# Expert loop of a decoder layer: tiles of 256 rows instead of 384, two units per PSUM bank, and the down weights split on GpSimd

### Which function is being tuned?

```python
def _L0_ffn_ref(x, router_w, router_b, gate_w, up_w, down_w):   # x 16x256x256, F = 1024
    logits = jnp.einsum('bth,eh->bte', x, router_w) + router_b
    topv, topi = jax.lax.top_k(logits, 2)
    gates = jax.nn.softmax(topv, axis=-1)
    def body(acc, inputs):
        e, gw, uw, dw = inputs
        w = jnp.sum(gates * (topi == e), axis=-1)
        h = jax.nn.silu(jnp.einsum('bth,fh->btf', x, gw)) * jnp.einsum('bth,fh->btf', x, uw)
        y = jnp.einsum('btf,hf->bth', h, dw)
        return (acc + y * w[..., None], None)
...
x = _layernorm(x + _L0_ffn_ref(x, ...), axis=-1)
```

### What was edited?

Tiles have 256 rows, and there are 39 of them. Gate and up of two units lie side by side in one PSUM bank each, so silu, h, its split and the split of gate and up weights come four times a tile with twice the columns. The down projection makes three matmuls of 256 columns for each unit and 128 rows, with units outermost, and ScalarE alone applies the gate to its result. GpSimd makes both parts of the down weights, four quarters per tile; ScalarE and VectorE no longer do. Both halves of the turned rows share one bank.

```diff
-TM = 384
+TM = 256
 WDQ = 4
+MM = 2
+MP = FM // MM
 NTILE = (2 * B * N + NE * (TM - 1)) // TM
...
         @block.tensor
             def tile(st):
                 pe.wait_ge(x_split, st.s + 1)
-                for m in range(FM):
-                    if st.since(1) or m >= 2:
-                        pe.wait_ge(h_ready, st.s * FM + (m - 1))
-                    pe.wait_ge(gu_split, st.s * FM + (m + 1))
...
-                            nc.tensor.matmul(out[m % 2][:, 0:TM], hi, x_hi[:, k], start=(k == 0), stop=False)
...
+                for g in range(MP):
+                    if st.since(1) or g >= 2:
+                        pe.wait_ge(h_ready, st.s * MP + (g - 1))
+                    pe.wait_ge(gu_split, st.s * MP + (g + 1))
+                    for i, bank in enumerate((g_bank, u_bank)):
+                        for j in range(MM):
+                            out, m = bank[g % 2][:, j * TM:(j + 1) * TM], g * MM + j
+                            for k in range(KT):
+                                hi, lo = (a[:, i, k, m * P:(m + 1) * P] for a in (gu_hi, gu_lo))
+                                nc.tensor.matmul(out, hi, x_hi[:, k], start=(k == 0), stop=False)
+                                nc.tensor.matmul(out, hi, x_lo[:, k], start=False, stop=False)
+                                last = nc.tensor.matmul(out, lo, x_hi[:, k], start=False, stop=(k == KT - 1))
+                        last.then_inc(gu_filled, 1)
...
-                                last = nc.tensor.matmul(out[:], hi, wd[:, st.par, m].rearrange("p a n -> p (a n)"),
-                                                        start=(m == 0), stop=(m == FM - 1))
-                            else:
-                                nc.tensor.matmul(out[:, 0:C], lo, wd[:, st.par, m, 0], start=False, stop=False)
...
+                for g in range(MP):
+                    pe.wait_ge(h_split, st.s * MP + (g + 1))
+                    for m in range(g * MM, (g + 1) * MM):
+                        for t in range(TMT):
+                            hi, lo = (a[:, m, t * P:(t + 1) * P] for a in (h_hi, h_lo))
+                            out = y_bank[t][:, 0:C]
+                            nc.tensor.matmul(out, hi, wd[:, st.par, m, 0], start=(m == 0), stop=False)
+                            nc.tensor.matmul(out, hi, wd[:, st.par, m, 1], start=False, stop=False)
+                            last = nc.tensor.matmul(out, lo, wd[:, st.par, m, 0], start=False, stop=(m == FM - 1))
...
         @block.scalar
+                for g in range(MP):
+                    act.wait_ge(gu_filled, st.s * (2 * MP) + (2 * g + 1))
...
+                    nc.scalar.activation(silu[:, g % 2].rearrange("p m t -> p (m t)"), g_bank[g % 2][:], ACT.Silu
+                                         ).then_inc(silu_ready, 1)
                     if st.before(NTILE - 1):
+                        act.wait_ge(gu_filled, st.s * (2 * MP) + (2 * g + 2))
+                        gu_part(following(st), g)
+                    act.wait_ge(h_ready, st.s * MP + (g + 1))
+                    nc.scalar.copy(h_hi[:, g * MM:(g + 1) * MM], h[:, g % 2]).then_inc(h_high, 1)
...
-                    for q in range(WDQ):
-                        wd_part(following(st), q)
...
+                    nc.scalar.activation(y[:, st.par, t], y_bank[t][:, 0:C], ACT.Identity,
+                                         scale=gate[:, st.par, t:t + 1]).then_inc(y_ready, 1)
...
         @block.vector
+                    nc.vector.tensor_tensor(h[:, g % 2].rearrange("p m t -> p (m t)"), u_bank[g % 2][:],
+                                            silu[:, g % 2].rearrange("p m t -> p (m t)"), ALU.mult).then_inc(h_ready, 1)
                     if st.before(NTILE - 1):
+                        gu_part(following(st), g)
+                    dve.wait_ge(h_high, st.s * MP + (g + 1))
+                    nc.vector.tensor_tensor(h_lo[:, g * MM:(g + 1) * MM], h[:, g % 2], h_hi[:, g * MM:(g + 1) * MM],
+                                            ALU.subtract).then_inc(h_split, 1)
...
         @block.gpsimd
+            def split(st):
+
+                for q in range(WDQ):
+                    if q == 0:
+                        pool.wait_ge(wd_loaded, st.s * 16 + 16)
+                        if st.since(2):
+                            pool.wait_ge(y_ready, st.s * TMT - TMT)
+                        alone(pool)
+                    cut = slice(q * DM, (q + 1) * DM)
+                    chain.link(nc.gpsimd.tensor_copy(wd[:, st.par, cut, 0], wd_raw[:, cut]))
+                    nc.gpsimd.tensor_tensor(wd[:, st.par, cut, 1], wd_raw[:, cut], wd[:, st.par, cut, 0], ALU.subtract
+                                            ).then_inc(wd_split, 1)
+
             gates(Step(0, 0, 0, 0, 0))
+            split(Step(0, 0, 0, 0, 0))
 
             def step(st):
                 if st.before(NTILE - 1):
+                    split(following(st))
                     gates(following(st))
                 add(st)
```

More of the change, by code:

```diff
@@ L1200, in experts @@
         x_hi, x_lo = sb("x_hi", [P, KT, TM], fp32r), sb("x_lo", [P, KT, TM], fp32r)
-        silu = sb("silu", [P, 2, TM])
-        h = sb("h", [P, 2, TM])
+        silu = sb("silu", [P, 2, MM, TM])
+        h = sb("h", [P, 2, MM, TM])
         h_hi, h_lo = sb("h_hi", [P, FM, TM], fp32r), sb("h_lo", [P, FM, TM], fp32r)
-        cross = sb("cross", [P, 2, C])
         y = sb("y", [P, 2, TMT, C])
@@ L1220, in experts @@
         u_bank = [bank(f"u{i}") for i in range(2)]
-        y_bank = [bank(f"y{i}") for i in range(2)]
-        t_bank = [bank(f"t{i}") for i in range(2)]
+        y_bank = [bank(f"y{i}") for i in range(TMT)]
+        t_bank = bank("t")
         map_ready, first_padded, padded = sem("map_ready"), sem("first_padded"), sem("padded")
@@ L1227, in experts @@
         gu_high, gu_split = sem("gu_high"), sem("gu_split")
-        wd_high, wd_split = sem("wd_high"), sem("wd_split")
+        wd_split = sem("wd_split")
         x_filled, x_high, x_split = sem("x_filled"), sem("x_high"), sem("x_split")
@@ L1231, in experts @@
         h_ready, h_high, h_split = sem("h_ready"), sem("h_high"), sem("h_split")
-        y_filled, cross_ready, y_ready = sem("y_filled"), sem("cross_ready"), sem("y_ready")
+        y_filled, y_ready = sem("y_filled"), sem("y_ready")
         gate_ready, rows_clear, added = sem("gate_ready"), sem("rows_clear"), sem("added")
@@ L1242, in following @@
             return Step(st.s + 1, 1 - st.par, st.half + st.par, st.low + 1, st.high + 1)
-        def y_place(st, t):
-            return (t + st.par * TMT) % 2
         @block.sync
@@ L1271, in load @@
                 if st.since(2):
-                    sp.wait_ge(gu_split, st.s * FM - FM)
+                    sp.wait_ge(gu_split, st.s * MP - MP)
                 for i, name in enumerate(("wg", "wu")):
@@ L1298, in turn @@
                     for t in range(TMT):
-                        last = nc.tensor.transpose(t_bank[k][:, t * P:(t + 1) * P],
+                        last = nc.tensor.transpose(t_bank[:, k * TM + t * P:k * TM + (t + 1) * P],
                                                    xs[:, st.par, t, k * P:(k + 1) * P], const[:, IDENT:IDENT + P])
@@ L1306, in tile @@
                 pe.wait_ge(x_split, st.s + 1)
-                for m in range(FM):
-                    if st.since(1) or m >= 2:
-                        pe.wait_ge(h_ready, st.s * FM + (m - 1))
-                    pe.wait_ge(gu_split, st.s * FM + (m + 1))
-                    for i, out in enumerate((g_bank, u_bank)):
-                        for k in range(KT):
-                            hi, lo = (a[:, i, k, m * P:(m + 1) * P] for a in (gu_hi, gu_lo))
-                            nc.tensor.matmul(out[m % 2][:, 0:TM], hi, x_hi[:, k], start=(k == 0), stop=False)
[L1315 to L1318, removed]
+                for g in range(MP):
[11 more added lines that the diff above has]
+                        last.then_inc(gu_filled, 1)
                 if st.before(NTILE - 1):
@@ L1321, in tile @@
                 pe.wait_ge(wd_split, st.s * WDQ + WDQ)
[L1322 to L1332, removed]
-                                last = nc.tensor.matmul(out[:], hi, wd[:, st.par, m].rearrange("p a n -> p (a n)"),
-                                                        start=(m == 0), stop=(m == FM - 1))
-                            else:
-                                nc.tensor.matmul(out[:, 0:C], lo, wd[:, st.par, m, 0], start=False, stop=False)
-                    last.then_inc(y_filled, 1)
+                if st.since(1):
+                    pe.wait_ge(y_ready, st.s * TMT)
+                for g in range(MP):
[7 more added lines that the diff above has]
+                            last = nc.tensor.matmul(out, lo, wd[:, st.par, m, 0], start=False, stop=(m == FM - 1))
+                            if m == FM - 1:
+                                last.then_inc(y_filled, 1)
             steps(pe, tile, total=NTILE, front=2, back=1)
@@ L1342, in _, with gu_part @@
```

(82 more changed lines are left out.)

### What did one profiled run look like?

The page is one execution under the profiler, slowest core; times in us unless marked ns, Lnnn a source line. Parts: engine busy times, 40 slices in busy tenths (PEclk is TensorE's granted clock), DMA queues, the critical chain, the costliest instruction groups (busy, mean ns, idle before and its releaser), DMA issues. The chain is left out here.

```text
span 1799.5 us, 37137 instructions
## 1 busy us (share of the span) xinstructions
PE 1606.7 (89%) x11278; PEld 1251.8 (70%) x11278; DVE 1189.2 (66%) x3321; ACT 951.5 (53%) x2250; POOL 412.3 (23%) x574
## 2 busy tenths in 40 slices
PE   6867999999779899999993899999999999999990
PEld 5745777777524444444442899999999999999990
DVE  2435666666367687787773777677777777777764
ACT  3432444444324445555553567666666766666654
POOL 2000232222201121221221222322322232222310
PEclk9987999999959899999996899999999999999995
DMA  8997889999715554545621834543554454455416
GB/s 220 266 249 140 186 179 191 197 200 197 190 38 150 144 130 119 141 120 122 144 74 52 298 122 149 175 149 117 172 168 124 145 175 154 120 164 175 117 12 195
DMA packets 223489, 278.12 MB, mean 155 GB/s; under 512 B 53184, under 2 KB 183744, under 8 KB 212288
## 3 DMA queue, kind: packets, MB, share of 16 engines
q1 hardware_dynamic: 205984, 255.04, 52.2%
q0 software_dynamic: 15600, 19.93, 5.5%
q10 hardware_dynamic: 1840, 2.35, 0.4%
HBM read 196.13 MB, written 80.33 MB: 154 GB/s over the span
## 5 line engine op out<-in xcount | busy, mean ns | idle before, releaser
L888 DVE TENSOR_REDUCE c_nm<-c_sm 128x1 f32<-128x333 f32 x512 | 245.5, 490 | 98.7 <-PE c_sm L539 93.8
L1333 PE MATMUL e_y<-e_wd,e_h_hi 128*128 128x512 f32 x696 | 252.5, 402 | 1.7
L784 ACT ACTIVATE c_pm<-c_st 128x512 f32<-128x512 f32 x256 | 139.4, 598 | 207.2 <-PE c_st L561 206.9
L1517 POOL DMA_INDIRECT scratch_sum<-e_y,e_home x87 | 137.7, 1582 | 347.3 <-DVE e_y L1479 320.8
L1465 DVE TENSOR_TENSOR e_h<-e_u,e_silu 128x384 f32<-128x384 f32 x232 | 129.4, 558 | 103.4 <-ACT e_silu L1375 103.4
L539 PE MATMUL c_sm<-ks,qs 96*128 96x333 bf16 x512 | 165.3, 331 | 24.9 <-DVE c_nm L888 11.9
L1375 ACT ACTIVATE e_silu<-e_g 128x384 f32<-128x384 f32 x232 | 113.9, 491 | 138.7 <-PE e_u L1316 138.7
L1437 DVE TENSOR_TENSOR e_gu_lo<-gu_raw,e_gu_hi 128x256 fp32r<-128x256 f32 x464 | 176.8, 423 | 8.3
L1336 PE MATMUL e_y<-e_wd,e_h_lo 128*128 128x256 f32 x696 | 181.6, 281 | 0.0
L1348 ACT CAST e_gu_hi<-gu_raw 128x256 fp32r<-128x256 f32 x464 | 162.6, 403 | 15.0 <-PEq L345 15.0
L1314 PE MATMUL e_g<-e_x_hi,e_gu_hi 128*128 128x384 f32 x464 | 156.5, 337 | 2.0 <-DVE e_x_lo L1450 2.0
(11 more groups left out here) (200 smaller groups left out, 3390.8 us busy)
## 6 DMA issues: line engine op xcount, KB each, us to landing
gu_raw<-in_wg SPq DMA_DIRECT2D x29, 1024.0 KB, 7.3
gu_raw<-in_wu SPq DMA_DIRECT2D x29, 1024.0 KB, 10.1
wd_raw<-in_wd SPq DMA_DIRECT2D x29, 1024.0 KB, 4.8
va<-scratch_v SPq DMA_DIRECT2D x32, 512.0 KB, 6.8
qs<-scratch_q SPq DMA_DIRECT2D x64, 192.0 KB, 3.1
e_xs<-scratch_xs SPq DMA_DIRECT2D x29, 390.0 KB, 11.0
scratch_v<-a_vo SPq DMA_DIRECT2D x16, 512.0 KB, 5.8
qs<-scratch_q SPq DMA_DIRECT2D x64, 128.0 KB, 3.0
```

The lines of the kernel that those rows point to most:

```text
L784: nc.scalar.activation(pm[:, g % 2, h % HU], st_bank[e][:, 0:wide], ACT.Exp, scale=SCALE).then_inc(st_drained, 1)
L888: nc.vector.reduce_max(nm[:, st.par, n // TT, n % TT:n % TT + 1], sm_bank[n % 2][:, 0:NK], AX.X, negate=True).then_inc(sm_drained, 1)
L1333: last = nc.tensor.matmul(out[:], hi, wd[:, st.par, m].rearrange("p a n -> p (a n)"), start=(m == 0), stop=(m == FM - 1))
L1517: pool.indirect_dma_start(out=hbm["sum"], out_offset=bass.IndirectOffsetOnAxis(ap=home[:, st.par, t:t + 1], axis=0), in_=y[:, st.par, t], ...
```

### How fast was the old version?

| What | Value |
|---|---|
| Time, median of 3 (lowest, highest) | 1802.8 us (1799.72, 1808.16) |
| Profiled execution: its own time, its span | 1801.36 us, 1799.5 us |
| TensorE matmuls busy | 1606.7 us, 89% of the span |
| VectorE, ScalarE, GpSimd busy | 1189.2, 951.5, 412.3 us |
| First expert matmul starts at | 997.58 us |
| VectorE subtraction, mean at 256, 384, 512 elements | 423, 551, 683 ns |
| ScalarE copy to high part, at 256, 384, 512 elements | 403, 514, 629 ns |
| Raw down weights, 1024 KB, issue to landing | 4.8 us |
| Rows of a tile, 390 KB, issue to landing | 11.0 us |
| Six transposes of the next rows, start to start of the next matmul | 0.57 us |

### What did the forecast say?

TensorE was taken to bound the expert loop: 39 tiles of 17.9 us, 700 us against 757 us, 57 us less, gives 1746 us; a few microseconds added for the down-weight ring make 1751 us, range 1738 to 1785 us.

### Faster or slower?

The kernel now needs 4.3% less time.

The changed kernel takes 1726.8 us (median of 4 runs, 1720.13 to 1729.39) against 1801.78 us for the kernel before (4 runs): a ratio of 0.9572, 95% interval 0.9536 to 0.9609, 75 us less.

What follows compares the result with a forecast made beforehand.

Steps and rivals of the forecast that it cites:

- fewer padded rows on TensorE: Expert loop: 9,984 rows instead of 11,136 remove more columns than shorter matmuls add in fixed cost; 57 us less.
- the price of a new tile: TensorE, new tile: 144 matmuls at 0.121 us, about 17.4 us, plus four transposes, about 0.5 us: 17.9 us.
- an allowance for a ring: Single buffer of raw down weights: gates, issue, landing, split, gates again, 17 to 19 us; a few microseconds added.
- The forecast of 14 us for GpSimd's work in a tile: GpSimd, new tile: split about 8 us with waits, two scatters 3.5 us, gates 2.3 us; fits in 17.9 us.
- a busy share of 99.80: Steady stretch before the change: TensorE's matmuls cover 99.80 of 100 us, so TensorE bounds the expert loop.
- the old tile's price: TensorE before the change: a tile of 150 instructions takes about 26.1 us, 29 tiles some 757 us.
- The strongest way to the other side: GpSimd half as slow again beside busy VectorE; 39 tiles take 840 us; slower by over 0.5% given 0.07.
- the 1880 us: Whole kernel's time, about 1880 us, if GpSimd's slowed split makes 39 tiles take 840 us.
- the feared 12 us: GpSimd's split of a tile's down weights, if its copy and subtraction run half as slow again: 12 us.
- the feared ring: Raw down weights' single buffer, with GpSimd's split slowed to 12 us: a ring of 21 to 22 us.

### Why the direction was right and the gain too small

**The main cause, forecast rightly: fewer padded rows on TensorE.** The expert loop is bound by TensorE, and its time follows the rows. The fixed worst-case list of tiles has 29 x 384 = 11,136 rows before and 39 x 256 = 9,984 after, 10.3% fewer. The loop took 759.3 us before and 684.7 us after, 74.6 us less: the whole gain. With the tile size changed alone the kernel took 1728.45 us against 1726.8 us for the whole change and 1801.78 us before: all of the gain within the spread of the runs. With four padding tiles added to the changed kernel, so that it has 11,008 rows, it took 1801.93 us, the time before again.

**The step that failed: the price of a new tile.** The forecast took 0.121 us for each of 144 matmuls of 256 columns and 0.5 us for four transposes, 17.9 us a tile, 700 us for 39. Measured was a tile of 17.46 us: 0.35 us for the transposes and 17.11 us for the 144 matmuls, 0.119 us each (0.1175 us in gate and up, 0.12 us in the down projection, and 0.1 us once at its start). So the loop took 684.7 us and not 700 us, 15 us of the 24 us by which 1751 us missed. The pace came from starts printed to 0.01 us, at a place where a short matmul stands between long ones. A hundredth on a matmul is 56 us on 39 x 144 of them; the distance over 24 like matmuls, divided by 24, would have been the number to take where there is one.

**The second part of the miss: an allowance for a ring that cost nothing.** The forecast added some 5 us for the loop of load, split and gates over the single buffer of raw down weights, thought to take 17 to 19 us. In the changed kernel GpSimd waited 6.8 us for those weights, all of it ahead of the steady part of the loop, and no wait of TensorE on a split shows; the tile kept its 17.46 us. The forecast of 14 us for GpSimd's work in a tile was too low: it was 15.8 us of the 17.46 us, which still fits.

**Missed: a wait in the old tile.** The forecast read from a busy share of 99.80 that matmuls fill the old tile. The trace before has 28 waits of 0.38 us on average, 10.6 us in all, where the third block of 128 rows waits for a bank that VectorE frees behind its part of the split. This did not spoil the old tile's price, which came from a count of instructions: 26.1 us against 26.14 us, and 757 us for a loop that took 759.3 us. That is 2 us of the miss, and another 1 us is the median of before, 1802.8 us when the forecast was made and 1801.78 us with one run more. But a tile of 256 rows has two blocks and two banks and cannot wait so, which the forecast left out. Against it stands what the shorter matmuls cost. In TensorE's starts the wait is 0.34 us a tile (two matmuls of 512 columns take 0.80 us there and 0.46 us elsewhere). Without it the old tile would take 25.80 us, two thirds of that are 17.20 us, and the new one takes 17.46 us, 0.26 us more, 10 us in 39 tiles. The wait was 29 x 0.34 us, also 10 us. The two cancel, which is why the time follows the rows so closely. That the wait ends where VectorE no longer has that part of the split is seen in a trace (the kernel before with the split on GpSimd); what it and the shorter matmuls are worth in time is worked out, and no run isolates it.

**The strongest way to the other side: the contention came, but by another path, and the 1880 us met by two runs are luck.** The forecast feared that GpSimd would be half as slow again beside a busy VectorE, and that its ring of load and split would then hold up the tile. GpSimd did slow down: its copy went from 612 to 879 ns and its subtraction from 1273 to 1507 ns, 9.5 us for a tile's split, not the feared 12 us. But VectorE slowed down as well: its subtraction of 512 elements of h took 946 ns on average beside GpSimd and 685 ns with the split back on ScalarE and VectorE. This is what costs time where it costs any. With one unit per group the changed kernel took 1873.74 us, with VectorE's subtraction of the up and gate weights at 1.43 us beside the split and 0.68 us after it, and TensorE waited 147 times for VectorE to free its banks. The same move at 384 rows made the kernel before 1886.07 us, with 82 such waits. In both runs GpSimd waited for raw weights only once (7.8 and 12.3 us), so the feared ring held nothing up.

Why the whole change escapes this is in part open. Grouped by two, VectorE has 2.82 us of TensorE's time for each group. And the split falls at another time: in the changed kernel GpSimd starts it at 1292.10 us, as TensorE starts the down projection (1291.90 us), and ends it at 1301.80 us, and VectorE has nothing to do from 1296.7 to 1300.85 us; with one unit per group it runs from 1297.87 to 1307.80 us, all within gate and up. No run separates the two.

So the three parts of the change are not three gains. The rows give the 75 us. GpSimd's split gives nothing (1726.55 us without it), and beside ungrouped steps it costs 147 us. The grouping gives next to nothing by itself: with the old narrow steps, the old down projection and no split on GpSimd, tiles of 256 rows took 1728.45 us. What it does is to make GpSimd's split harmless.

The rows of this case bear out what the Trainium skill says on the page "SBUF — State Buffer", section "Who interferes with whom": a VectorE instruction with two SBUF inputs contends with a GpSimd instruction that reads SBUF, and one with at most one SBUF input does not, outside VectorE's two-port modes. With one unit per group, beside GpSimd's split, VectorE's subtractions with two SBUF inputs doubled (0.41 to 0.83 us, 0.68 to 1.43 us); its product with one input in PSUM stayed at 0.41 us.

### What carries over to other kernels?

Where one engine is covered and the work is padded to a worst case, count the columns that the padding costs: here tiles of 256 rows in place of 384 remove 10.3% of the rows, and one changed number gave 73 of the 75 us, while reading 3 MB of weights for every 256 rows instead of every 384 stayed hidden at a DMA share of 0.62. Before work goes from VectorE to GpSimd, look at what VectorE runs at that moment: if it subtracts one SBUF tile from another, both engines slow down, as here, and where the bottleneck engine waits for VectorE's chain of steps, it pays. Test the parts of a change one at a time, since one part may only repair what another breaks.

### What did the runs show of the hardware that was not expected?

- The slowdown between the two engines is mutual and reaches a factor of three for one instruction: a subtraction of 384 elements on VectorE took 0.55 us alone and up to 1.66 us beside GpSimd's subtraction. In the changed kernel GpSimd's subtraction took 2.15 us beside VectorE's and 1.30 us while VectorE was idle.
- GpSimd's indirect scatters took 2210 ns on average in the changed kernel and 1593 ns with the split back on ScalarE and VectorE. The scatters then fall at another time of the tile; the cause is open.
- A matmul of 256 columns with a weight load of its own keeps a pace of 0.1175 us, although the load alone is shown as 188 ns long: a load's duration in the rows is not its price.
- The expert loop starts between 990.22 us and 1005.43 us after the span's start in these kernels, though the stages ahead of it have the same code; a few microseconds of a whole kernel's time are therefore not due to the loop.
